# Attention with a routed expert layer on one Trainium2 core: mixing and output projection earlier in a half batch, both norms ahead of other VectorE work, and three of four heads of a group subtracted by ScalarE

## The chip, the cores and the metric

The kernel runs on one core of one Trainium2 chip. The metric is the device time of one execution in microseconds. Five engines work side by side, each in the order of its own instruction list: TensorE (PE; its weight loads are listed as PEld), VectorE (DVE), ScalarE (ACT), GpSimd (POOL) and SyncE (SP), which issues most DMAs. They meet through semaphores. An instruction that waits holds back everything behind it on its own engine.

## The reference

For 32 sequences of 256 tokens of width 128 (T = 256, D = 128), one attention layer (8 query heads in 2 groups, keys and values from latents of width 32, causal mask, softmax), then a norm, a mixing layer, a second norm, a router that picks 2 of 8 experts for each token, the expert layer and a last norm:

```python
scores = jnp.einsum('bqhrd,bkhd->bhrqk', q, k) * scale
scores = jnp.where(causal, scores, jnp.finfo(scores.dtype).min)
probs = jax.nn.softmax(scores, axis=-1)
y = jnp.einsum('bhrqk,bkhd->bqhrd', probs, v)
...
n = layer_norm(x, g1, be1)
x = res + n + (n @ mix_w + mix_b)
n = layer_norm(x, g2, be2)
probs = jax.nn.softmax(flat @ router_w, axis=-1)
topw, topi = jax.lax.top_k(probs, TOP_K)
...
h = jax.nn.silu(jnp.einsum('td,edf->tef', flat, w1) + b1)
y = jnp.einsum('tef,efd->ted', h, w2) + b2
```

## The kernel before

The program has three stages. The first (here: the attention stage) does attention, both norms, the mixing and the routing for all 32 sequences, and GpSimd writes each token's row into one queue for each expert in DRAM. The second takes 72 blocks of 256 queued rows through their expert. The third adds the two expert results of each token and does the last norm. The change lies in the first stage.

**Steps.** Each engine has a function `step(b)` that does its share of step b; `in_fours` (L69) writes out the first and the last steps and puts the rest, 16 steps from b = 12 to 27, in a loop. A step does pieces of several sequences: scores and softmax of b, the tail of attention of b-1 and b-2, the norms of b-2 and b-3, the router of b-4. A step has two halves.

**First half**, for group 1 of sequence b. PE: scores(b, 1), the transposes (fill) of group 0, keys, the values of (b-1, 1), queries, then transposes of x2 and of the centred a. DVE: maxima of scores(b, 1) (L1045, L1046), subtract (L1055, L1057), latents (L1070: ylT from the broadcast reciprocals), and in even steps route pieces 2 to 16, in odd ones 18 to 29. ScalarE: exp of two fills, the copy to k_sb, its part of the subtraction (L909), the copy to ys (L925), exp of the third fill, the copy to q_sb, and others.

**Second half.** PE: scores(b+1, 0), the fills of group 1, values(b, 0), the logits and v (L733, L737), mixed (L776: centred a times the mixing matrix), x_to_columns (L701) and project_out (L755: attention output projection, and every second step two small products for the routing). DVE: maxima and subtraction for scores(b+1, 0), reciprocals (L1064) of the softmax sums of b-1, router (L1080) of b-4, second_norm (x2 at L1102, statistics L1088 and L1091) of b-3, first_norm (a_sb at L1111, the same statistics lines) of b-2. Route pieces 0 and 1, or 17, open the next first half. ScalarE: exp of two fills, subtraction, ys, exp, v_sb and xT.

**The scores and the subtraction.** The scores of four heads fill four of the eight PSUM banks (the tile `scores`), so the next scores wait until both engines have subtracted. negm holds the negated maxima. DVE subtracts heads 0 to SUB_DVE[g] - 1 in two instructions, ScalarE each further head in two (256 and 128 columns).

**The reciprocals' way.** The softmax sums stand in another layout than their use. SP sends them from ys to DRAM and back (L376, L378), DVE takes reciprocals (L1064), SP sends these to DRAM (L381), waits until they are there, and reads them back broadcast over partitions in four DMAs (L386, tile rec_bc). latents of that sequence (L1070) wait for it in the next step's first half; its result ylT feeds project_out in the second.

**The ring of banks.** The other four banks pass round in the order of RING, one string for each half; `ring_free` lets an entry wait until the entry four places before it has been read, as `readers` lists.

**GpSimd** does for each step: cen (L529, from a and its mean), the factors of the old second norm (ve2, r2, mr2, nb2; L534 to L541), two or one queue writes (L513), the factors of the first norm (L544 to L548), x12, x1, x1c (L551 to L559), then three or two queue writes. second_norm waits for x1c; router needs r2.

Of the kernel before, what the change touches and what calls it, by code (L numbers as in the profile page):

```python
# [10 lines left out]
ALU = mybir.AluOpType  # L11
# [11 lines left out]
EXPERTS = 8  # L23
BLOCK = 2 * P
ROW = 132
SUB_DVE = (2, 2)


class Item:
# [51 lines left out]
def build(nc, x, wq, wk_down, wv_down, wk_up, wv_up, wo, g1, be1, mix_w, mix_b, g2, be2, router_w, w1, b1, w2, b2, out):  # L81
# [22 lines left out]
    with ExitStack() as ctx:  # L104
# [81 lines left out]
        ve1 = sb("ve1", [P, 2, QT], part=attention)  # L186
        rs1 = sb("rs1", [P, 2, QT], part=attention)
        ve2 = sb("ve2", [P, QT], part=attention)
        r2 = sb("r2", [P, QT], part=attention)
        mr2 = sb("mr2", [P, QT], part=attention)  # L190
        nb2 = sb("nb2", [P, QT], part=attention)
        x1 = sb("x1", [P, QT, D], part=attention)
# [115 lines left out]
        CONSTS = 28  # L308
        LAG = dict(before=2, after=8, first=3)

        RING = ("f0 f1 k pv f2 q x2t ct", "f0 f1 pv f2 v m1 xt wvo")
        RING = [(name, half) for half in range(2) for name in RING[half].split()]

        def readers(name, half, b):
# [134 lines left out]
        def _(pool):  # L449
# [68 lines left out]
            def step(b):  # L518
                even = b.parity == 0
                q = b.pair_shift(-4)  # L520
                if even:
                    fetch(q)
                c, old = b.shift(-3), b.shift(-4)
                if c.exists():

                    wait(pool, a_dve, c.n(A_DVE, 5))
                    wait(pool, ct_done, c.n(1))
                    wait(pool, a_pool, c.n(A_POOL))
                    pool.tensor_tensor(cen[:], a_sb[:], mv1[:, :, 0].unsqueeze(2).broadcast_to([P, QT, D]),  # L529
                                       ALU.subtract).then_inc(a_pool, 1)  # L530
                if old.exists():

                    wait(pool, b_dve, old.n(B_DVE, 6))
                    pool.tensor_scalar(ve2[:], mv2[:, :, 1], EPS, None, ALU.add, ALU.bypass).then_inc(b_pool, 1)  # L534
                    wait(pool, b_pool, old.n(B_POOL, 1))
                    wait(pool, z2_done, old.n(1))
                    pool.tensor_tensor(r2[:], ve2[:], half_neg[:, 0:QT], ALU.pow).then_inc(b_pool, 1)
                    wait(pool, b_pool, old.n(B_POOL, 2))
                    pool.tensor_tensor(mr2[:], mv2[:, :, 0], r2[:], ALU.mult).then_inc(b_pool, 1)
                    wait(pool, b_pool, old.n(B_POOL, 3))  # L540
                    pool.tensor_scalar(nb2[:], mr2[:], -1.0, None, ALU.mult, ALU.bypass).then_inc(b_pool, 1)  # L541
                enqueue(q, range(0, 2) if even else range(5, 6))
                if c.exists():
                    pool.tensor_scalar(ve1[:, 0], mv1[:, :, 1], EPS, None, ALU.add, ALU.bypass).then_inc(a_pool, 1)  # L544
                    pool.tensor_scalar(ve1[:, 1], mv1[:, :, 1], 1.0 + EPS, EPS * EPS, ALU.mult, ALU.add
                                       ).then_inc(a_pool, 1)
                    wait(pool, a_pool, c.n(A_POOL, 3))
                    pool.tensor_tensor(rs1[:].rearrange("p k t -> p (k t)"), ve1[:].rearrange("p k t -> p (k t)"),  # L548
                                       half_neg[:, 0:2 * QT], ALU.pow).then_inc(a_pool, 1)
                if old.exists():  # L550
                    pool.tensor_tensor(x12[:, bass.ds(old.n(QT), QT), :], x1[:], x2[:], ALU.add).then_inc(b_pool, 1)  # L551
                if c.exists():
                    wait(pool, a_pool, c.n(A_POOL, 4))
                    if old.exists():
                        wait(pool, b_pool, old.n(B_POOL, 5))
                    pool.tensor_tensor(x1[:], cen[:], rs1[:, 0].unsqueeze(2).broadcast_to([P, QT, D]),
                                       ALU.mult).then_inc(a_pool, 1)
                    wait(pool, a_pool, c.n(A_POOL, 5))
                    pool.tensor_tensor(x1c[:], x1[:], c1[:].unsqueeze(1).broadcast_to([P, QT, D]),  # L559
                                       ALU.add).then_inc(a_pool, 1)  # L560
                enqueue(q, range(2, 5) if even else range(6, 8))
# [35 lines left out]
        def _(pe):  # L597
# [203 lines left out]
            def step(b):  # L801
                scores(b, 1)
                fill(b, 0, 0)
                fill(b, 0, 1)
                keys(b.shift(1), b)
                values(b.shift(-1), 1, b)
                fill(b, 0, 2)
                queries(b.shift(1), b)
                x2_to_columns(b.shift(-4), b)
                centred_to_columns(b.shift(-3), b)  # L810

                scores(b.shift(1), 0)
                fill(b, 1, 0)
                fill(b, 1, 1)
                values(b, 0, b)
                fill(b, 1, 2)
                values_and_logits(b.shift(1), b.shift(-4), b)
                mixed(b.shift(-3), b)
                x_to_columns(b.shift(2), b)
                project_out(b.shift(-2), b.pair_shift(-3) if b.parity == 0 else None, b)  # L820
                if isinstance(b.group, int) and NB <= b.off < NB + EXPERTS * FT // 8:
                    fold_b1(b.off - NB)

# [58 lines left out]
        def _(act):  # L882
# [44 lines left out]
            def step(b):  # L927
                c, p = b.shift(1), b.shift(1).parity
                exps(b, 0, 0)
                exps(b, 0, 1)  # L930
                move(c, k_read, b, "k", 0, k_sb[:, p].rearrange("p g t -> p (g t)"), k_done, s_done, c.n(8, -8))
                subtract(b, 1)
                q = b.pair_shift(-3)
                if q.exists() and b.parity == 0:
                    wait(act, r_dve, q.n(R_DVE, 2))
                    nc.scalar.activation(expd[:], shifted[:], ACT.Exp).then_inc(r_act, 1)
                keep_values(b.shift(-1), 1, b)
                exps(b, 0, 2)
                move(c, q_read, b, "q", 0, q_sb[:, p].rearrange("p g t -> p (g t)"), q_done, s_done, c.n(8, -8))
                d = b.shift(-4)  # L940
                move(d, x2t_read, b, "x2t", 0, x2T[:], x2t_done, lg_done, d.n(1))
                d = b.shift(-3)
                move(d, ct_read, b, "ct", 0, cenT[:], ct_done, m1_done, d.n(1))
                d = b.shift(-4)
                if d.exists():
                    wait(act, b_pool, d.n(B_POOL, 4))
                    for t in range(QT):
                        ins = nc.scalar.activation(rows_all[:, bass.ds(d.n(QT, t), 1), 0:D], x2[:, t:t + 1], ACT.Identity,
                                                   bias=nb2[:, t:t + 1], scale=r2[:, t:t + 1])
                    ins.then_inc(z2_done, 1)  # L950

                exps(b, 1, 0)
                exps(b, 1, 1)
                subtract(b.shift(1), 0)
                keep_values(b, 0, b)
                exps(b, 1, 2)
                move(c, v_read, b, "v", 1, v_sb[:, p].rearrange("p t g l -> p (t g l)"), v_done, pv_done, c.n(8, -8))
                d = b.shift(2)
                move(d, xt_read, b, "xt", 1, xT[:], xt_done, v_done, d.n(1))
# [45 lines left out]
        def _(dve):  # L1005
# [66 lines left out]
            def router(c, b):  # L1072
                if c.exists():
                    if b.shift(1).exists():
                        wait(dve, v_read, b.shift(1).n(1, 1))
                    wait(dve, lg_done, c.n(1, 1))
                    wait(dve, b_pool, c.n(B_POOL, 2))
                    for t in range(QT):
                        at = 2 * GROUPS * LAT + t * EXPERTS
                        ins = v.scalar_tensor_tensor(logits[:, c.parity, t], ring("v", 1, b)[:, at:at + EXPERTS],  # L1080
                                                     r2[:, t:t + 1], rb[:], ALU.mult, ALU.add)
                    ins.then_inc(lg_read, 1)

            def stats(src, st, mv, done, value):
# [8 lines left out]
            def second_norm(c, b):  # L1093
                if c.exists():
# [6 lines left out]
                    for t in range(QT):  # L1101
                        v.scalar_tensor_tensor(x2[:, t], o[:, t * P:(t + 1) * P], rs1[:, 1, t:t + 1], x1c[:, t],  # L1102
                                               ALU.mult, ALU.add).then_inc(b_dve, 1)
                    stats(x2, st2, mv2, b_dve, lambda k: c.n(B_DVE, 2 + k))

            def first_norm(c, b):
                if c.exists():
# [2 lines left out]
                    wait(dve, a_pool, c.n(A_POOL, 3 - A_POOL))  # L1110
                    v.tensor_tensor(a_sb[:], ring("wvo", 1, b)[:, 0:T].rearrange("p (t d) -> p t d", t=QT),  # L1111
                                    xr[:, c.parity], ALU.add).then_inc(a_dve, 1)
                    stats(a_sb, st1, mv1, a_dve, lambda k: c.n(A_DVE, 1 + k))

            down8 = iota_down[:].unsqueeze(1).broadcast_to(small)
# [68 lines left out]
            def step(b):  # L1184
# [13 lines left out]

                maxes(b.shift(1), 0)
                subtract(b.shift(1), 0)  # L1200
                reciprocals(b.shift(-1))
                router(b.shift(-4), b)
                second_norm(b.shift(-3), b)
                first_norm(b.shift(-2), b)

            in_fours(dve, NB, step, **LAG)

# [130 lines left out]
```

## Time and profile before

| | us |
|---|---|
| Median of 3 runs (range) | 914.0 (912.45 to 915.15) |
| The profiled execution | 914.19 |
| Its span, first to last instruction | 912.4 |
| PE busy | 713.6 (78%) |
| DVE busy | 621.8 (68%) |
| ACT busy | 519.1 (57%) |
| POOL busy | 498.2 (55%) |

The profile page shows the span in 40 slices of 22.8 us; each digit is the busy share in tenths:

```profile
PE   5886999998989898989897650699999999992000
DVE  2443688888787878788887457376776777674564
ACT  1474667666665666666665121566666666761433
POOL 2001435676666665666667777255555555555453
PEclk9999999999999999999999755799999999997555
```

Slices 3 to 22 or so are the steps with scores, the weak ones after them the steps that only drain the pipeline and the planning of the expert blocks, slices 26 to 37 the expert blocks, and the last the final norm. PEclk is the share of its full clock that TensorE was granted. A row of a timeline gives the start, the time from the first to the last instruction of a merged run, engine and line, what is written from what, and in square brackets the idle time of the engine before it and what ended it.

### The profile page before, as it was taken

The page shows a single profiled execution, that of the slowest core. Times are in us where ns is not written, and L with a number is a line of the kernel's source. Part 1 is how long each engine was busy: PE and PEld are TensorE (multiplying, and loading weights), DVE is VectorE, ACT ScalarE, POOL GpSimd, SP SyncE. Part 2 cuts the span into 40 slices and gives each one's busy share as a digit, 9 for nine tenths or more (in the row PEclk, how much of TensorE's full clock was granted, in tenths as well). Part 3 has the DMA queues.
Part 4 walks back from the last instruction along what each step waited for, and adds up shares of the span by engine and source line. Part 5 has one row for each costly group of instructions (what it writes and reads, how often), then busy time and mean ns, then how long its engine had stood idle before and what let it go on. Part 6 is the DMA issues. An engine that isn't in the chain of part 4 may idle for free.

```text
span 912.4 us, 28775 instructions
## 1 busy us (share of the span) xinstructions
PE 713.6 (78%) x8257; PEld 620.2 (68%) x8258; DVE 621.8 (68%) x2211; ACT 519.1 (57%) x1295; POOL 498.2 (55%) x728
## 2 busy tenths in 40 slices
PE   5886999998989898989897650699999999992000
PEld 4665777776767676767676540699999999992000
DVE  2443688888787878788887457376776777674564
ACT  1474667666665666666665121566666666761433
POOL 2001435676666665666667777255555555555453
PEclk9999999999999999999999755799999999997555
DMA  4017111222121211212111103222222222222554
GB/s 122 19 27 232 50 38 45 68 57 62 48 63 49 59 54 51 56 55 56 54 56 49 45 24 95 61 77 76 68 79 73 79 69 71 71 75 75 172 174 138
DMA packets 95484, 65.99 MB, mean 72 GB/s; under 512 B 19779, under 2 KB 84906, under 8 KB 95417
## 3 DMA queue, kind: packets, MB, share of 16 engines
q1 hardware_dynamic: 86712, 48.09, 19.7%
q0 software_dynamic: 8704, 17.06, 5.7%
q8 instruction: 35, 0.57, 0.3%
q14 instruction: 33, 0.26, 0.1%
HBM read 41.18 MB, written 24.97 MB: 72 GB/s over the span
## 4 chain that ended last, share of the span: by engine, by line
PE 39%; DVE 20%; issue 17%; ACT 9%; POOL 7%; DMA 4%; SPq 2%; DVEq 1%; POOLq 0%; ACTq 0%
PE bank L863 13%; PE scores L851 4%; PE scores L852 4%; PE scores L853 4%; DVE negm L1046 3%; PE bank L670 3%; ACT diff L909 3%; POOL queue_scratch L513 2%; DVE st L1088 2%; DMA yv<-y_scratch 2%; PE scores L645 2%; PE bank L839 2%; PE bank L685 2%; ACT ys L925 2%; DVE x L1102 1%
## 5 line engine op out<-in xcount | busy, mean ns | idle before, releaser
L572 POOL DMA_INDIRECT y_scratch<-yb,dest x144 | 140.4, 975 | 121.6 <-DVE gate_b L1267 96.2
L899 ACT ACTIVATE probsT<-bank 128x512 f32<-128x512 f32 x192 | 110.7, 609 | 116.0 <-PE bank L670 116.0
L979 ACT ACTIVATE hT<-scores,b_cur 128x256 f32<-128x256 f32 x288 | 113.2, 475 | 76.8 <-PE scores L853 75.7
L863 PE MATMUL bank<-w_sb,hT 128*128 x1152 | 140.2, 275 | 0.0
L863 PEld LDWEIGHTS bank<-w_sb,hT 128*128 128x128 f32 x1152 | 134.2, 192 | 0.0
L670 PE MATMUL bank<-ident,diff 128*128 128x128 f32 x768 | 115.9, 289 | 7.5 <-DVE x L1102 7.4
L909 ACT ACTIVATE diff<-scores,negm 128x256 f32<-128x256 f32 (+1 forms) x256 | 86.8, 423 | 41.9 <-DVE negm L1046 41.9
L529 POOL TENSOR_TENSOR cen<-a_sb,mv 128x256 f32<-128x256 f32 x32 | 19.6, 612 | 160.8 <-DVE mv L1091 160.8
L1045 DVE TENSOR_REDUCE negm<-scores 128x4 f32<-128x1024 f32 x64 | 78.0, 1219 | 37.4 <-PE scores L655 36.8
L670 PEld LDWEIGHTS bank<-ident,diff 128*128 128x128 f32 x768 | 84.9, 145 | 24.1 <-issue 12.7
L851 PE MATMUL scores<-zT_hi,w_cur 128*128 128x256 f32 x288 | 87.7, 304 | 0.2
L852 PE MATMUL scores<-zT_lo,w_cur 128*128 128x256 f32 x288 | 81.9, 284 | 0.0
L853 PE MATMUL scores<-zT_hi,w_cur 128*128 128x256 f32 x288 | 81.4, 283 | 0.0
L513 POOL DMA_INDIRECT queue_scratch<-stage,slots x64 | 66.3, 1036 | 20.5 <-issue 20.5
L513 POOL DMA_INDIRECT queue_scratch<-rows_all,slots x64 | 65.5, 1024 | 20.4 <-issue 19.9
L645 PE MATMUL scores<-k_sb,q_sb 32*128 32x256 f32 x512 | 47.1, 436 | 33.3 <-ACT q_sb L919 31.2
L685 PE MATMUL bank<-probsT,v_sb 128*32 128x256 f32 (+1 forms) x1024 | 68.2, 339 | 2.3 <-DVE a_sb L1111 1.8
L1273 DVE CAST w_cur<-w_sb 128x512 fp32r x72 | 32.9, 457 | 51.3 <-ACT hT L979 32.5
L689 PE MATMUL bank<-probsT,ones_col 128*32 128x256 f32 (+1 forms) x1024 | 66.0, 330 | 0.0
L998 ACT ACTIVATE o_sb<-acc,nb,r 128x128 f32<-128x128 f32 x64 | 26.3, 482 | 58.1 <-POOL nb L591 58.1
L851 PEld LDWEIGHTS scores<-zT_hi,w_cur 128*128 128x128 f32 x288 | 55.4, 192 | 0.9 <-issue 0.6
L852 PEld LDWEIGHTS scores<-zT_lo,w_cur 128*128 128x128 f32 x288 | 55.7, 193 | 0.0
(197 smaller groups left out, 1723.9 us busy)
## 6 DMA issues: line engine op xcount, KB each, us to landing
xb<-queue_scratch SPq DMA_DIRECT2D x72, 132.0 KB, 2.2
rec_bc<-recips_scratch SPq DMA_DIRECT2D x128, 64.0 KB
yv<-y_scratch SPq DMA_DIRECT2D x32, 256.0 KB, 3.2
xq<-in_L_attn_x SPq DMA_DIRECT2D x32, 128.0 KB, 2.3
xr<-in_L_attn_x SPq DMA_DIRECT2D x32, 128.0 KB, 2.3
out<-o_sb SPq DMA_DIRECT2D x16, 256.0 KB, 2.2
y_scratch<-yb,dest POOLq DMA_INDIRECT x144
queue_scratch<-pad_rows SPq DMA_DIRECT2D x16, 132.0 KB, 2.7
```

The costliest lines, as they stand in the source:

```text
L513: pool.indirect_dma_start(out=queue_d, out_offset=bass.IndirectOffsetOnAxis(ap=slots[:, q.parity, k, t:t + 1], axis=0), in_=row, in_offset ...
L572: pool.indirect_dma_start(out=y_d, out_offset=bass.IndirectOffsetOnAxis(ap=dest[:, p, m:m + 1], axis=0), in_=yb[:, p, m, :], in_offset=Non ...
L670: ins = tr(o[:, r * P:(r + 1) * P], diff[:, g, r, at:at + P], ident[:])
L685: mm(o[LAT * r:LAT * (r + 1), at:T], v_sb[:, p, n, g, :], pt, start=first, stop=not first, skip_group_check=True)
L851: mm(o, hi, zT_hi[:, p], start=True, stop=False)
L852: mm(o, hi, zT_lo[:, p], start=False, stop=False)
L853: ins = mm(o, lo, zT_hi[:, p], start=False, stop=True)
L863: ins = mm(bank[4 + p][:, m * P:(m + 1) * P], hT[:, p, f, m * P:(m + 1) * P], w2_sb[:, bass.ds(e, 1), f, :].rearrange("p e d -> p (e d)"), ...
L899: nc.scalar.activation(probsT[:, g, f].rearrange("p r k -> p (r k)"), ring(f"f{f}", g, c)[:], ACT.Exp).then_inc(exp_done, 1)
L909: ins = nc.scalar.activation(diff[:, g, r, at:at + n], X[:, r, at:at + n], ACT.Identity, bias=negm[:, g, t, r:r + 1])
L979: nc.scalar.activation(hT[:, p, f, :], bank[2 * p + f // 2][:, (f % 2) * BLOCK:(f % 2 + 1) * BLOCK], ACT.Silu, bias=b1_cur[:, p, f:f + 1]) ...
L1045: v.tensor_reduce(negm[:, g, 1], X[:, :, 0:T], axis=AX.X, op=ALU.max, negate=True)
```

## The change

Five edits, all in the attention stage:

- PE does mixed and project_out right behind the first two fills of the second half, ahead of values(b, 0). The second string of RING follows: `m1 wvo` stand before `pv`, and `xt` is last.
- DVE does in the second half, behind the subtraction: x2 of second_norm, a of first_norm, then both statistics (`both_stats`), then reciprocals, then router. Before, it did reciprocals, router, second_norm with its statistics, first_norm with its statistics.
- r2 gets two buffers, by the parity of its sequence, since the router that reads it now stands behind the norm work.
- SUB_DVE goes from (2, 2) to (1, 1): DVE subtracts one head of four in each half, ScalarE three.

```diff
-SUB_DVE = (2, 2)
+SUB_DVE = (1, 1)
...
-        RING = ("f0 f1 k pv f2 q x2t ct", "f0 f1 pv f2 v m1 xt wvo")
+        RING = ("f0 f1 k pv f2 q x2t ct", "f0 f1 m1 wvo pv f2 v xt")
...
-        r2 = sb("r2", [P, QT], part=attention)
+        r2 = sb("r2", [P, 2, QT], part=attention)
...
                 fill(b, 1, 0)
                 fill(b, 1, 1)
+                mixed(b.shift(-3), b)
+                project_out(b.shift(-2), b.pair_shift(-3) if b.parity == 0 else None, b)
                 values(b, 0, b)
                 fill(b, 1, 2)
                 values_and_logits(b.shift(1), b.shift(-4), b)
-                mixed(b.shift(-3), b)
                 x_to_columns(b.shift(2), b)
-                project_out(b.shift(-2), b.pair_shift(-3) if b.parity == 0 else None, b)
...
                         v.scalar_tensor_tensor(x2[:, t], o[:, t * P:(t + 1) * P], rs1[:, 1, t:t + 1], x1c[:, t],
                                                ALU.mult, ALU.add).then_inc(b_dve, 1)
-                    stats(x2, st2, mv2, b_dve, lambda k: c.n(B_DVE, 2 + k))
...
+            def both_stats(c, old):
+                if old.exists():
+                    stats(x2, st2, mv2, b_dve, lambda k: old.n(B_DVE, 2 + k))
+                if c.exists():
                     stats(a_sb, st1, mv1, a_dve, lambda k: c.n(A_DVE, 1 + k))
...
                 maxes(b.shift(1), 0)
                 subtract(b.shift(1), 0)
+                second_norm(b.shift(-3), b)
+                first_norm(b.shift(-2), b)
+                both_stats(b.shift(-2), b.shift(-3))
                 reciprocals(b.shift(-1))
                 router(b.shift(-4), b)
-                second_norm(b.shift(-3), b)
-                first_norm(b.shift(-2), b)
```

## Rows read from the trace of the kernel before

**Rows 1.** Busy time by windows, three stretches: us, busy by engine (instructions), clock, DMA share, GB/s

```profile
core 0: us, PE busy (x) PEld busy (x) DVE busy (x) ACT busy (x) POOL busy (x), PEclk, DMA share, GB/s
126.31:211.87 85.56, 78.49 (x1123) 63.34 (x1123) 71.66 (x229) 58.64 (x149) 51.87 (x82) 1.00 0.20 54
211.87:453.28 241.41, 216.44 (x2992) 171.07 (x2993) 195.81 (x609) 156.32 (x394) 159.19 (x248) 0.99 0.20 55
453.28:481.37 28.09, 26.08 (x375) 21.10 (x375) 23.43 (x77) 19.52 (x51) 19.68 (x31) 1.00 0.18 51
```

**Rows 2.** Waits from 110 to 520 us: who waited for whom: us, times, longest

```profile
DVE logits L1080 <- ACT v_sb L919: 36.2, 26, 2.4
...
PE scores L645 <- ACT q_sb L919: 25.0, 26, 1.2
```

**Rows 3.** Timeline of all engines in one step of the loop: start, us, instruction

```profile
300.53 0.68 DVE L1070 TENSOR_TENSOR ylT<-rec_bc,ys 128x512 f32<-128x512 f32 x1
...
302.99 0.71 PE L645 MATMUL scores<-k_sb,q_sb 32*128 32x256 f32 x8 [0.98 <-ACT q_sb L919]
...
304.42 1.22 DVE L1045 TENSOR_REDUCE negm<-scores 128x4 f32<-128x1024 f32 x1
...
306.27 1.36 ACT L909 ACTIVATE diff<-scores,negm 128x256 f32<-128x256 f32 x4 [0.52 <-DVE negm L1046]
...
307.43 0.24 DVE L1064 RECIPROCAL recips<-sums 128x16 f32<-128x16 f32 x1
...
308.88 0.36 DVE L1080 SCALAR_TENSOR_TENSOR logits<-bank,r,rb 128x8 f32<-128x8 f32 x2 [1.21 <-ACT v_sb L919]
309.20 0.61 DVE L1102 SCALAR_TENSOR_TENSOR x<-bank,rs,x1c 128x128 f32<-128x128 f32 x2
...
309.34 1.73 SPq L386 DMA_DIRECT2D rec_bc<-recips_scratch  x4
...
309.86 0.71 PE L645 MATMUL scores<-k_sb,q_sb 32*128 32x256 f32 x8
...
312.27 1.23 DVE L1045 TENSOR_REDUCE negm<-scores 128x4 f32<-128x1024 f32 x1
...
315.16 0.68 DVE L1070 TENSOR_TENSOR ylT<-rec_bc,ys 128x512 f32<-128x512 f32 x1
```

**Rows 4.** Timeline of PE, the scores that follow

```profile
317.52 0.71 PE L645 MATMUL scores<-k_sb,q_sb 32*128 32x256 f32 x8 [1.06 <-ACT q_sb L919]
```

**Rows 5.** Groups by line and form, the loop's stretch: count, busy us, mean ns, idle

```profile
L1055 DVE TENSOR_TENSOR diff<-scores,negm 128x512 f32<-128x512 f32 x32 | 22.1, 692 | 4.6 <-DVE negm L1046 1.2
...
L1057 DVE TENSOR_TENSOR diff<-scores,negm 128x256 f32<-128x256 f32 x32 | 13.3, 415 | 0.0
```

**Rows 6.** Timeline near 500 us, where DVE waited for the broadcast

```profile
497.82 0.25 DVE L1064 RECIPROCAL recips<-sums 128x16 f32<-128x16 f32 x1 [1.15 <-DMA sums<-sums_scratch]
...
499.72 1.77 SPq L386 DMA_DIRECT2D rec_bc<-recips_scratch  x4
...
503.31 0.69 DVE L1070 TENSOR_TENSOR ylT<-rec_bc,ys 128x512 f32<-128x512 f32 x1 [0.55 <-DMA rec_bc<-recips_scratch]
```

**Rows 7.** Busy time by windows, one second half of the loop

```profile
226.89:234.99 8.10, 8.10 (x98) 6.45 (x99) 5.42 (x15) 5.03 (x12) 5.79 (x7) 0.79 0.13 33
```

**Rows 8.** Timeline of DVE in a written-out step

```profile
170.57 1.22 DVE L1045 TENSOR_REDUCE negm<-scores 128x4 f32<-128x1024 f32 x1 [0.20 <-PE scores L655]
...
173.37 0.24 DVE L1064 RECIPROCAL recips<-sums 128x16 f32<-128x16 f32 x1
```

**Rows 9.** Timeline of SP, the longest of six broadcast issues between 126 and 212 us

```profile
161.48 3.23 SPq L386 DMA_DIRECT2D rec_bc<-recips_scratch  x4
```

**Rows 10.** Timeline of DVE at the stall near 90 us

```profile
90.63 0.25 DVE L1064 RECIPROCAL recips<-sums 128x16 f32<-128x16 f32 x1 [10.74 <-DMA sums<-sums_scratch]
```

**Rows 11.** Timelines of DVE and POOL where the pipeline begins to drain

```profile
482.82 1.22 DVE L1045 TENSOR_REDUCE negm<-scores 128x4 f32<-128x1024 f32 x1
...
490.93 0.61 POOL L529 TENSOR_TENSOR cen<-a_sb,mv 128x256 f32<-128x256 f32 x1 [1.02 <-DVE mv L1091]
```

More of the change, by code:

```diff
@@ L536, in step @@
                     wait(pool, z2_done, old.n(1))
-                    pool.tensor_tensor(r2[:], ve2[:], half_neg[:, 0:QT], ALU.pow).then_inc(b_pool, 1)
+                    pool.tensor_tensor(r2[:, old.parity], ve2[:], half_neg[:, 0:QT], ALU.pow).then_inc(b_pool, 1)
                     wait(pool, b_pool, old.n(B_POOL, 2))
-                    pool.tensor_tensor(mr2[:], mv2[:, :, 0], r2[:], ALU.mult).then_inc(b_pool, 1)
+                    pool.tensor_tensor(mr2[:], mv2[:, :, 0], r2[:, old.parity], ALU.mult).then_inc(b_pool, 1)
                     wait(pool, b_pool, old.n(B_POOL, 3))
@@ L948, in step @@
                         ins = nc.scalar.activation(rows_all[:, bass.ds(d.n(QT, t), 1), 0:D], x2[:, t:t + 1], ACT.Identity,
-                                                   bias=nb2[:, t:t + 1], scale=r2[:, t:t + 1])
+                                                   bias=nb2[:, t:t + 1], scale=r2[:, d.parity, t:t + 1])
                     ins.then_inc(z2_done, 1)
@@ L1080, in router @@
                         ins = v.scalar_tensor_tensor(logits[:, c.parity, t], ring("v", 1, b)[:, at:at + EXPERTS],
-                                                     r2[:, t:t + 1], rb[:], ALU.mult, ALU.add)
+                                                     r2[:, c.parity, t:t + 1], rb[:], ALU.mult, ALU.add)
                     ins.then_inc(lg_read, 1)
```

## The prediction, made before the changed kernel ran

> **What bounds the kernel now.** I began with the stage table: the attention part runs to about 550 us, the expert blocks from 578 to 860, and nothing in the diff touches the second. Then three stretches of the attention by windows [rows 1]. L1070 runs once a step: 6 steps in 85.56 us (written out, 14.26 us a step), 16 in the loop's 241.41 us (15.09), 2 in 28.09 us (14.05). No engine fills them: in the loop PE works 90% and DVE 81%. So a ring of waits sets the step, and the waits [rows 2] name its idle joints: VectorE 36.2 us before the logits (for ScalarE's v_sb), TensorE 25.0 us before the scores (for q_sb).
>
> One step in order of time [rows 3, 4] shows the ring. DVE: maxima of scores(b+1, 0) at 304.42; subtraction; reciprocals at 307.43; then 1.21 us idle until v_sb is copied; logits 308.88; x2 309.20 and all norm work; only at 312.27 the maxima of scores(b, 1), although these scores began at 309.86 and take about 1 us. These late maxima delay ScalarE's subtraction, then ys, exp, q_sb, and so the scores at 317.52. The half that ends there took 7.66 us, the one before 6.87.
>
> **What the change removes.** Norms move ahead of the logits and mixing moves ahead of the values on PE, so DVE no longer idles 1.21 us inside the block. DVE's subtraction drops from two heads to one: 128x512 becomes 128x256 and 128x256 becomes 128x128. The two forms take 692 and 415 ns [rows 5]; the first saves 0.28, the second by the same slope 0.14, together 0.42 us a half (bounds 0.28 and 0.55, half of both). ScalarE gets two more ACTIVATEs: four take 1.36 us [rows 3], so +0.68 us a half.
>
> The rule table of the Trainium skill's page "ScalarE: Activation LUTs" (Rules for kernel authors) says that adds belong on VectorE, not on ScalarE. The rows agree on the price, 0.68 against 0.42 us. By that rule alone the move is a loss; its price is the third rival.
>
> **What it adds: a wait.** The diff also puts `reciprocals` behind both norms. Its result leaves for DRAM and comes back as rec_bc, and latents (L1070) needs it in the next first half, on the same in-order DVE, ahead of the route and the next maxima. How long is that trip? Where DVE really waited for it, at 497.82, it took 5.49 us until 503.31 [rows 6]: 1.90 to the first broadcast issue, 1.77 for four issues, 1.82 to landing and wake. In the loop the issues start 1.91 after the reciprocals and take 1.73 (307.43, 309.34; 15 of 16 steps 1.71 to 1.75) [rows 3]. So 5.5 us; bounds 5.2 (0.3 less landing) and 6.1. Today L1070 starts 7.73 us after the reciprocals, so the trip has 2.2 us of cover. The change spends it: the reciprocals come one norm block (2.9) later, less 0.42, while the first-half maxima come earlier.
>
> So the new ring, all on DVE and this trip, in the loop:
> - maxima to end of subtraction: 307.43 - 304.42 = 3.01, less 0.42: 2.59
> - both norms: 312.27 - 309.20 = 3.07, less 0.17 for the small route copy ahead of 312.27: 2.90. Their inputs are there: x1c was ready before, mixed and wvo now come right behind the first two fills. Putting a behind x2 before both statistics removes no DVE instruction, 0
> - trip: 5.5. Within it lie the reciprocal itself, router (0.32), a bit of route, maxima and subtraction of (b, 1); together about 3.4, so DVE should idle about 2 us here
> - latents and route until the next maxima: 304.42 - 300.53 = 3.89 [rows 3]
>
> Sum 14.88 against 15.09. PE and ScalarE fit inside: counted from the second-half maxima, subtraction and norms end at 5.5, reciprocals, router and route at 6.3, the maxima of (b, 1) at 8.2, ScalarE's subtraction at 10.3 (k_sb comes first, then 2.04), its ys, exp and q_sb at 11.9, scores at 13.6: 1.3 us of slack. Two halves of the loop stretch, such as 226.89 to 234.99 at a mean granted clock of 0.79, were 1.1 us longer than the usual 7.0 [rows 7]; the slack hides these. Loop: 16 x -0.21 = -3.3, of which 2.2 are these two halves.
>
> Written-out steps [rows 8]: 173.37 - 170.57 = 2.80 less 0.42 = 2.38; norms 2.7 (no loop overhead, estimate from the 2.90); latents and route 3.89 as above in even steps, shorter in odd ones (DVE idles 0.20 before 170.57, which ends an odd one), 3.6 taken. The four broadcast issues take longer here, up to 3.23 [rows 9], the six steps average 2.2, so the trip is 5.9. Sum 14.6 against 14.26: 6 x 0.3 = +1.9. The last three, against 14.05: +1.5.
>
> Once each:
> - First steps, no norms yet: DVE is on time already, so the third head only delays q_sb. At most 0.68 in each of four first halves; part lies in ScalarE's wait for PE's queries: +1.4.
> - The stall at 90.63: DVE waits 10.74 us for the sums while the expert weights load [rows 10]; behind it came both norms before the next maxima. Now they are done during the wait: -2.6 for the norms, +0.68 for the head: -2.0.
> - Drain: the last GpSimd chain starts with cen at 490.93, 8.11 us after the last second-half maxima at 482.82 [rows 11]. New: 2.38 + 2.7 + 0.4 (mv to cen) = 5.5 to 5.7. POOL stays busy from there to the end of the stage, so -2.4 is kept.
>
> The second buffer of r2 costs nothing: same instruction, other address. Ring order of banks: f2 now waits for exp f1, logits for x2 (0.4 us on PE), keys for the router; each falls inside the slack. SP issues the same DMAs; xr and xq queue behind the broadcast and go out later, a step ahead of their use: 0.
>
> Total: 1.4 - 2.0 + 1.9 - 3.3 + 1.5 - 2.4 = -2.9 us. The profiled execution took 914.19 (span 912.4, 1.8 around it), 0.2 above the median of 914.0. Forecast: **911.3 us**.
>
> **Rivals.**
> B, faster: the trip is hidden. If rec_bc is back within 5.1 us, ScalarE and PE set the step: 7.66 + 6.87 = 14.53 in the loop, and the written-out steps stay as they are. 16 x -0.56 + 1.4 - 2.0 - 2.4 = -12: 902. For it: late v_sb was the largest DVE wait. Against it: 5.49 measured, and DVE cannot pass latents.
>
> C, slower: the trip is longer than 5.5 in its new place. Xr beside it lands in over 2 us, and one loop row of 16 has 2.98 us of issues. It decides from 5.7 us on, where the ring reaches 15.09. At 6.0 in all 25 steps with norms: +12.5, 924. The Trainium skill's page "DMA: Bandwidth & Descriptors" (Latency and other measured facts) says that HBM answers much more slowly under high load. The stretch moves 55 GB/s [rows 1] before and after, which speaks against that as a cause.
>
> D, slower: ScalarE's third head sets the first half. It has its full price of 0.68 where the maxima do not start 0.6 us earlier; over 31 steps +20: 931. Against it: the norms no longer wait for v_sb, so maxima of (b, 1) start about 1 us earlier relative to their scores, as soon as they are complete.
>
> E: nothing moves, because the earlier mixing was already ready and PE's order is otherwise full: 914.
>
> **How the numbers follow.** Forecast 0.60 (own range 907 to 916), B 0.16, C 0.15, D 0.06, E 0.03. Range 903 to 921: the forecast's whole range, the partial forms of B (trip of 5.2) and of C (5.8). What can be told from no change is 0.3%, 2.7 us: below 911.3 faster. The forecast stands on that edge; its 0.60 splits 0.27 faster, 0.29 same, 0.04 slower. With B 0.43 faster, with E 0.32 same, with C and D 0.25 slower.
>
> **What would show it.** In the waits of the changed kernel: the 36.2 us before the logits gone; in its place a DVE wait at latents for DMA rec_bc, about 2 us a step in some 25 steps, 5.5 us behind the reciprocals. Steps of 14.9 us in the loop and near 14.6 before it. In the first half, maxima within 0.3 us of complete scores in odd and even steps. ScalarE subtraction 2.0 us instead of 1.36. DVE busy down by 62 x 0.42 = 26 us. The stall near 90 us followed at once by maxima. Wrong would be: no wait for rec_bc and steps under 14.6 (B); a distance of over 5.7 us (C); a wait of PE for q_sb above 1 us with the maxima no earlier (D).

## The result: 932.2 us where 911.3 was forecast, and the profile after

| | before | after |
|---|---|---|
| Median of 4 runs each (range) | 914.6 (912.45 to 915.67) | 932.2 (929.71 to 934.74) |
| Ratio, with its 95% interval | | 1.0196 (1.0158 to 1.0234) |
| The profiled execution, its span | 914.19, 912.4 | 930.6, 928.8 |

The kernel became 1.96% slower, outside the range of 903 to 921 and on the other side of no change. From the profile page of the changed kernel, busy time of the engines and the chain that ended last:

```profile
PE 717.2 (77%) x8257; PEld 626.7 (67%) x8258; DVE 609.6 (66%) x2211; ACT 557.1 (60%) x1423; POOL 496.5 (53%) x728
...
PE 39%; DVE 20%; issue 14%; DMA 11%; ACT 6%; SPq 5%; POOL 4%; DVEq 1%; POOLq 0%; ACTq 0%
```

DVE gave up 12.2 us of work and ScalarE took 38.0 more, but the time lies in no engine's work. DMA's share of the chain went from 4% to 11%. The same stretches as in [rows 1], now in the changed kernel (stretch, us, busy time and instructions of each engine, granted clock, DMA share, GB/s), then one half near the stall, and two stretches around one first half of the loop:

```profile
129.19:220.30 91.11, 78.65 (x1122) 63.33 (x1123) 69.60 (x227) 65.53 (x173) 50.25 (x82) 1.00 0.18 52
220.30:468.20 247.90, 217.77 (x2992) 175.05 (x2993) 188.46 (x610) 175.96 (x458) 161.39 (x248) 0.97 0.19 54
468.20:498.41 30.21, 26.25 (x375) 21.11 (x375) 23.44 (x75) 21.94 (x59) 19.90 (x31) 1.00 0.18 47
...
98.54:107.88 9.34, 9.34 (x98) 8.22 (x99) 4.95 (x17) 5.14 (x14) 0.61 (x1) 0.67 0.06 14
...
323.30:325.20 1.90, 1.90 (x34) 1.61 (x34) 0.00 (x0) 0.37 (x1) 1.21 (x4) 0.50 0.10 31
323.29:332.31 9.02, 8.01 (x89) 6.20 (x89) 6.31 (x16) 6.01 (x16) 6.88 (x12) 0.82 0.23 67
```

With the instructions equal, every stretch is longer: 15.18 us a step written out (was 14.26) and 15.49 in the loop (was 15.09). By stage, beside the terms of the sum (the last scores of all, of a first half, begin at 505.73 and end the fourth stage; they began at 488.19 before):

| stage | forecast | measured on the span |
|---|---|---|
| up to the written-out steps (first steps and stall) | -0.6 | +2.9 |
| six written-out steps | +1.9 | +5.6 |
| 16 steps of the loop | -3.3 | +6.5 |
| last steps with scores | +1.5 | +2.6 |
| the rest (drain) | -2.4 | -1.1 |
| sum | -2.9 | +16.4 |

The longest waits of DVE and of PE among the steps, 110 to 530 us (who waited for whom, us, times, longest):

```profile
DVE ylT L1070 <- DMA rec_bc<-recips_scratch: 37.3, 24, 4.0
...
DVE negm L1045 <- PE scores L655: 32.5, 24, 2.7
...
PE bank L701 <- DVE ranks L1150: 11.9, 8, 1.9
...
PE bank L701 <- DVE mv L1091: 4.8, 4, 1.3
```

The first answers [rows 2] as forecast: the 36.2 us before the logits are gone (2.1 us are left), and 37.3 us of waiting for the broadcast reciprocals stand in their place. The wait of DVE for the scores and the two before L701 were in no step of the forecast. Both rows of L701 are one wait, 16.7 us in 12 steps: in each of the twelve the copy of the ranks (L1150) ends 0.10 to 0.13 us before L701 starts, also in the four that the view puts down to L1091. The timeline shows where it comes from, two steps of the loop in order of time (start, us, engine, line, out<-in, and in brackets the idle time before it and what ended it):

```profile
302.44 1.23 DVE L1045 TENSOR_REDUCE negm<-scores 128x4 f32<-128x1024 f32 x1 [0.49 <-PE scores L655]
...
304.92 0.60 DVE L1102 SCALAR_TENSOR_TENSOR x<-bank,rs,x1c 128x128 f32<-128x128 f32 x2
...
307.38 0.25 DVE L1064 RECIPROCAL recips<-sums 128x16 f32<-128x16 f32 x1
...
312.65 0.69 DVE L1070 TENSOR_TENSOR ylT<-rec_bc,ys 128x512 f32<-128x512 f32 x1 [1.44 <-DMA rec_bc<-recips_scratch]
...
317.06 1.23 DVE L1045 TENSOR_REDUCE negm<-scores 128x4 f32<-128x1024 f32 x1
...
318.92 1.98 ACT L909 ACTIVATE diff<-scores,negm 128x256 f32<-128x256 f32 x6 [1.08 <-DVE negm L1046]
...
319.55 0.60 DVE L1102 SCALAR_TENSOR_TENSOR x<-bank,rs,x1c 128x128 f32<-128x128 f32 x2
...
320.40 0.47 DVE L1088 BATCH_NORM_STATS2 st<-x 128x6 f32<-128x128 f32 x2
...
322.01 0.25 DVE L1064 RECIPROCAL recips<-sums 128x16 f32<-128x16 f32 x1
...
322.55 0.21 DVE L1150 COPY ranks<-bank 128x64 f32<-128x64 f32 x1
322.89 0.47 PE L701 MATMUL bank<-ident,xq 128*128 128x128 f32 x2 [1.40 <-DVE ranks L1150]
323.29 1.24 PE L645 MATMUL scores<-k_sb,q_sb 32*128 32x256 f32 x8
...
325.29 1.23 DVE L1045 TENSOR_REDUCE negm<-scores 128x4 f32<-128x1024 f32 x1 [2.53 <-PE scores L655]
...
327.77 0.68 DVE L1070 TENSOR_TENSOR ylT<-rec_bc,ys 128x512 f32<-128x512 f32 x1
...
...
333.52 1.22 DVE L1045 TENSOR_REDUCE negm<-scores 128x4 f32<-128x1024 f32 x1 [0.90 <-PE scores L655]
```

The step from 302.44 to 317.06 is the forecast ring: subtraction, norms, reciprocals, the way through DRAM, latents, route. It took 14.62 us (forecast 14.88). The next, from 317.06 to 333.52, took 16.46; it begins in the second half of an even b and is called an even step here. Here PE stands still for 1.40 us ahead of x_to_columns (L701), until DVE has copied the routing ranks (L1150; L1146 in the kernel before). The copy itself takes 0.21 us; it is late because it opens the next first half, behind norms, reciprocals and router. The scores behind it begin at 323.29, and their maxima at 325.29.

This wait comes from one entry of RING. The second string puts `xt` last, four places behind `wvo`, so it has the bank of `wvo`, and project_out's bank in an even step has a second reader: `readers` adds the ranks copy, route piece 17. In the old order that bank was next used by an entry of the following first half, and the copy was early enough.

The stall of the first steps, timeline of SP, DVE and PE in the changed kernel:

```profile
67.75 0.34 SPq L381 DMA_DIRECT2D recips_scratch<-recips  x1
...
71.02 1.71 SPq L386 DMA_DIRECT2D rec_bc<-recips_scratch  x4
...
73.24 0.47 SPq L394 DMA_DIRECT2D w_sb<-in_L_ffn_w  x1
...
92.71 0.25 DVE L1064 RECIPROCAL recips<-sums 128x16 f32<-128x16 f32 x1 [11.12 <-DMA sums<-sums_scratch]
92.88 1.16 DVE L1045 TENSOR_REDUCE negm<-scores 128x4 f32<-128x1024 f32 x1
...
98.54 1.24 PE L645 MATMUL scores<-k_sb,q_sb 32*128 32x256 f32 x8 [0.68 <-ACT q_sb L919]
```

The maxima now follow the reciprocals at once, as forecast. But the reciprocals run at 92.71 where [rows 10] had them at 90.63, so the next scores begin at 98.54 against 98.64 before, and the half that they open takes 9.34 us at a granted clock of 0.67, against 6.54 at 1.00.

### The profile page after: what moved, and what is told of

Read it like the earlier page. It is cut to its first block, busy times and chain, and to the rows that moved or that the text cites. A ratio compares the mean times of both kernels' runs of the same rounds, so it can differ in the third digit from the quotient of the medians.

```text
span 928.8 us, 28875 instructions
## 1 busy us (share of the span) xinstructions
PE 717.2 (77%) x8257; PEld 626.7 (67%) x8258; DVE 609.6 (66%) x2211; ACT 557.1 (60%) x1423; POOL 496.5 (53%) x728
## 4 chain that ended last, share of the span: by engine, by line
PE 39%; DVE 20%; issue 14%; DMA 11%; ACT 6%; SPq 5%; POOL 4%; DVEq 1%; POOLq 0%; ACTq 0%
PE bank L863 14%; DMA rec_bc<-recips_scratch 4%; PE scores L851 4%; PE scores L852 4%; PE scores L853 4%; ACT diff L909 4%; DMA recips_scratch<-recips 3%; SPq L386 3%; PE bank L670 3%; PE scores L645 3%; DVE st L1088 2%; DMA yv<-y_scratch 2%; DVE negm L1046 2%; POOL queue_scratch L513 2%; PE bank L711 2%
## 5 line engine op out<-in xcount | busy, mean ns | idle before, releaser
L909 ACT ACTIVATE diff<-scores,negm 128x256 f32<-128x256 f32 (+1 forms) x384 | 126.6, 433 | 43.6 <-DVE negm L1046 43.6
L670 PEld LDWEIGHTS bank<-ident,diff 128*128 128x128 f32 x768 | 86.0, 146 | 16.4 <-issue 12.5
L645 PE MATMUL scores<-k_sb,q_sb 32*128 32x256 f32 x512 | 49.0, 452 | 36.0 <-ACT q_sb L919 33.0
L645 PEld LDWEIGHTS scores<-k_sb,q_sb 32*128 32x128 f32 x512 | 22.3, 194 | 49.8 <-issue 49.7
```

The source lines that it names most:

```text
L645: mm(X[:, r, 0:T], q_sb[lat, p, g, P:T], k_sb[lat, p, g, :], start=True, stop=False, skip_group_check=True)
L670: ins = tr(o[:, r * P:(r + 1) * P], diff[:, g, r, at:at + P], ident[:])
L909: ins = nc.scalar.activation(diff[:, g, r, at:at + n], X[:, r, at:at + n], ACT.Identity, bias=negm[:, g, t, r:r + 1])
```

## The experiments

Three reasons stood against each other: X, the wait of x_to_columns (the entry `xt`) for the ranks copy as a ring beside the trip; T, the trip of the reciprocals, from which the rest follows; and D, the third rival of the prediction, ScalarE's third head (the expectations call it H). Every kernel was timed against the kernel before on its own chip (913.8, 913.2 and 913.4 us in the three groups; 914.6 beside the changed kernel), so differences of medians between groups are good to 1 or 2 us; the ratios are the safer measure.

| kernel | us | ratio (95%) | a step of the loop |
|---|---|---|---|
| e1_recips_first | 921.4 | 1.0095 (1.0067 to 1.0124) | 15.10 |
| e2_ranks_early | 931.3 | 1.0175 (1.0141 to 1.0210) | 15.30 |
| e3_recips_ranks | 895.2 | 0.9805 (0.9781 to 0.9829) | 14.07 |
| e4_two_heads | 942.9 | 1.0317 (1.0299 to 1.0336) | 16.04 |
| b1_one_head | 952.3 | 1.0430 (1.0405 to 1.0455) | 16.27 |
| b2_dve_order | 993.8 | 1.0867 (1.0808 to 1.0927) | 17.85 |
| e8_recips_mid | 897.3 | 0.9820 (0.9790 to 0.9850) | 14.12 |
| e5_two_heads_new_order | 879.7 | 0.9632 (0.9613 to 0.9652) | 13.60 |
| e6_heads_1_2 | 878.4 | 0.9620 (0.9602 to 0.9637) | 13.51 |
| e9_heads_1_3 | 879.0 | 0.9617 (0.9594 to 0.9641) | 13.51 |
| e7_no_ranks_early | 902.4 | 0.9868 (0.9839 to 0.9898) | 14.47 |

### e1: the reciprocals first again

```diff
                 subtract(b.shift(1), 0)
+                reciprocals(b.shift(-1))
                 second_norm(b.shift(-3), b)
                 first_norm(b.shift(-2), b)
                 both_stats(b.shift(-2), b.shift(-3))
-                reciprocals(b.shift(-1))
```

> The changed kernel with the reciprocals put back directly behind the subtraction, ahead of both norms; nothing else. Theory T (the trip of the reciprocals is what costs): the DVE wait for rec_bc (37.3 us in 24 times) is gone, second-half maxima start within 0.3 us of complete scores, and the time falls by more than 15 us, to 905 to 915. Theory X (TensorE's wait for the copy of the ranks, in every second step, and the lowered clock behind it, are what cost): the rec_bc wait goes, but PE's wait before L701 stays at more than 1 us in every second step and halves of 9 us remain, 920 to 930. Theory H (ScalarE's third head costs): nothing to gain from either, 925 to 932.

Measured: 921.4 us, 10.9 less than the changed kernel. Waits of PE among the steps:

```profile
PE bank L701 <- DVE ranks L1150: 10.2, 8, 1.5
PE bank L701 <- DVE mv L1091: 4.4, 4, 1.2
```

The wait for rec_bc is down to 2.2 us. The loop's step is that of before all the same (15.10 against 15.09), the written-out ones stay above (14.82 against 14.26), and the wait for the ranks copy stays almost whole (it was 11.9 and 4.8): the trip is not all of it.

### e2: the ranks copy early

```diff
-                else:
-                    route(q, 17, 18)
                 maxes(b, 1)
...
                 first_norm(b.shift(-2), b)
+                if even:
+                    route(q, 17, 18)
                 both_stats(b.shift(-2), b.shift(-3))
```

> The changed kernel with the copy of the ranks taken half a step earlier: in the even step's second half, directly behind a of first_norm, where its product has just been made; the reciprocals stay behind the norms. Theory X: PE's wait for the ranks (11.9 us in 8 times in the waits) and the halves with lowered clock behind it go, 912 to 918, the time that the prediction's ring gives. Theory T: the rec_bc wait takes the place, 925 to 932. Theory H: 925 to 932.

Measured: 931.3 us, 1 less than the changed kernel, within the noise of both; X had expected 912 to 918 and missed. Timeline of DVE:

```profile
322.32 1.22 DVE L1045 TENSOR_REDUCE negm<-scores 128x4 f32<-128x1024 f32 x1
...
332.61 0.69 DVE L1070 TENSOR_TENSOR ylT<-rec_bc,ys 128x512 f32<-128x512 f32 x1 [2.11 <-DMA rec_bc<-recips_scratch]
...
336.99 1.23 DVE L1045 TENSOR_REDUCE negm<-scores 128x4 f32<-128x1024 f32 x1
...
351.71 1.22 DVE L1045 TENSOR_REDUCE negm<-scores 128x4 f32<-128x1024 f32 x1
```

The quiet steps show the trip's ring by itself: 14.67 and 14.72 us. But the mean is 15.30. The trip took 5.8 to 6.9 us in 5 of the 16 steps of the loop. Counted from second-half scores, 13 steps took 14.54 us on the mean and three 17.5 to 19.8, each with a first half at a lower granted clock. Waits from 110 to 520 us, PE at 278.94, and the window of the longest of these halves:

```profile
DVE ylT L1070 <- DMA rec_bc<-recips_scratch: 62.3, 27, 3.7
...
PE bank L733 <- DVE x L1102: 14.1, 13, 2.6
...
278.94 0.61 PE L733 MATMUL bank<-rgc,x2T 128*128 128x8 f32 x4 [2.45 <-DVE x L1102]
...
280.80:290.89 10.09, 9.05 (x89) 6.77 (x89) 5.79 (x18) 6.14 (x17) 7.29 (x13) 0.73 0.27 67
```

The first was 33.3 over the same window in the changed kernel. There the late scores of the even steps had mostly covered the trip (no wait stands before the L1070 at 327.77), so taking them away uncovered it. The second shows what a long trip does in the new order of banks: the maxima come late, x2 behind them too, and PE, whose logits now need the bank that x2 reads, waits 2.45 us at 278.94. The half behind that ran at 0.73. So the trip alone, without the wait for the ranks, makes a kernel of 931 us.

### e3: both

The edits of e1 and e2 together.

> Both of the two former edits: reciprocals ahead of the norms, ranks copied in the even step. If T and X are two separate rings that hide each other, this gains more than the sum of the two singles: halves of 7.5 and 6.5 us (14.0 a step in the loop, 13.9 before it), 893 to 902. If one of them alone is the cause, it is within 3 us of that single.

Measured: 895.2 us, inside X's 893 to 902. It is the decisive run: one repair gives 11 us, the other 1, both 37 (by the ratios 9, 2 and 36). Windows, the loop:

```profile
213.18:438.30 225.12, 207.91 (x2993) 168.16 (x2993) 183.28 (x609) 175.32 (x458) 159.06 (x248) 1.00 0.21 59
```

PE's busy time fell by 9.9 us with equal instructions, and the mean granted clock rose from 0.97 to 1.00. From e2 to e3 nothing but the place of the reciprocals differs, and that is worth 36 us here, though only 11 next to the late ranks. No half of e3's loop shows a lower clock. How much of the gain is the clock and how much the waits, no run separates.

### e4 and b1: the heads by themselves

```diff
-SUB_DVE = (1, 1)
+SUB_DVE = (2, 2)
```

on the changed kernel is e4; the opposite edit on the kernel before is b1.

> The changed kernel with two heads of four subtracted by DVE again, as before the change; orders as in the changed kernel. Theory H (the third head on ScalarE costs 0.68 us a first half, net of 0.42 us on DVE): faster than the changed kernel by 6 us or more, below 926. Theories T and X (a ring through DVE sets the step): DVE's part of the ring grows by 0.35 us a half, so it is slower than the changed kernel by 3 to 15 us, 935 to 947.

> The kernel before, all orders as before, only the number of heads changed: DVE subtracts one of four, ScalarE three. In the old order ScalarE's subtraction is in the ring in both halves (it delays v_sb, on which DVE waits, and q_sb, on which TensorE waits): 0.68 twice a step less what DVE gives back, 925 to 945. If instead DVE alone were the bound, it would gain 0.42 us a half: 895 to 908. If the third head's price is a cause of the changed kernel's loss, this run is slower than before.

Measured: e4 942.9, 10.7 above the changed kernel: ScalarE's third head is a gain there, and D falls as the reason of the loss. Up to the written-out steps D holds: e4 is there at 124.06, the changed kernel at 129.19. b1 952.3, 39 above the kernel before and beyond the 945 that had been expected at most. Waits of DVE in b1:

```profile
DVE logits L1080 <- ACT v_sb L919: 63.4, 25, 3.0
```

This wait was 36.2 [rows 2]. In the old order ScalarE's head delays v_sb, DVE stands in front of the logits, and behind them stand both norms and the next maxima. So the head's price is paid on the ring in both halves: 1.18 us a step in the loop (16.27 against 15.09), near twice the 0.62 that ScalarE's part grew by. Nine halves of that loop ran at 0.79, where two did before. In the changed order DVE's chain is in the ring, and the same edit takes work off it.

### b2: DVE's new order alone

The kernel before with both_stats and DVE's order as in the change (and r2 in two buffers), but PE's old order and two heads.

> The kernel before with VectorE's new order alone (x2, a, both statistics, reciprocals, router, with r2 double); TensorE's order and two heads for DVE as before. Theory T with the old order of TensorE: a now waits for project_out at the end of TensorE's half, the reciprocals start later still, and DVE waits for rec_bc in every step: 935 to 960. If VectorE's order alone is harmless (the loss lies in TensorE's new order and the heads), 908 to 920.

Measured: 993.8, against 935 to 960 expected. Waits of DVE:

```profile
DVE a_sb L1110 <- PE bank L755: 48.5, 25, 3.1
...
DVE ylT L1070 <- DMA rec_bc<-recips_scratch: 44.1, 26, 2.4
```

a now stands in front of the reciprocals and waits for project_out, which is PE's last work of the half. Then the trip starts late and is not covered. DVE's order needs PE's early project_out; without it, it costs 80 us. PE's order alone was not tried, since by the program it could not end: the logits' bank would wait for x2, which DVE would do only behind the router that waits for the logits.

### e7: only the ranks copy back in its late place

e6 (below) without the early ranks copy.

> The 878.4 us kernel (reciprocals ahead of the norms, heads 1 and 2) with the copy of the ranks back in the odd step's first half: the wait of x_to_columns for it alone. Theory X: PE waits for the ranks in every second step, with a lowered clock behind some of these waits: 893 to 908. If the wait for the ranks only costs where DVE is late from the trip, 878 to 884.

Measured: 902.4 us against 878.4 for e6: 24 us for where a 0.21 us copy stands. Waits of PE:

```profile
PE bank L701 <- DVE ranks L1150: 9.0, 8, 1.4
...
PE bank L701 <- DVE mv L1091: 4.2, 4, 1.3
```

Together 13.2 us are PE's wait for the copy. The rest is not followed step by step; four first halves behind such a wait took 8.5 to 8.6 us at 0.80, and the granted clock of the loop is 0.98 against 1.00.

### e8: how late the reciprocals may be

As e3, but the reciprocals behind x2, a and the ranks copy, ahead of both statistics.

> Ranks copied early, the reciprocals behind x2, a and the ranks copy but ahead of both statistics: they stand about 1.3 us behind the place that gave 895, and 1.4 us ahead of the place that gave 931. If a trip of 5.5 us closes a ring with DVE, its length is 14.9 less 1.4, below the 14.07 of the other ring: the position costs nothing until the ring is the longer one, 894 to 899. If each microsecond of delay costs by itself, it lies half way, 909 to 917.

Measured: 897.3 us, 2 above e3, the intervals overlap. The wait for rec_bc is 20.1 us (19 times) where e3 has 5.8 (10 times), and a step is 14.12 against 14.07. So x2 and a ahead of the reciprocals (0.85 us, 319.55 to 320.40 in the changed kernel) are covered. The statistics (1.61 us, to 322.01) are not: moved behind the reciprocals, as they are here, they give 34 us against e2. That is the form of two rings of which the longer one sets the step: the first 0.85 us of delay cost nothing beyond the noise, and somewhere in the next 1.61 us the trip's ring becomes the longer one. The place in between was not run.

### e5, e6 and e9: the heads in the repaired order

On e3, SUB_DVE is (2, 2), (1, 2) and (1, 3). The first number is that of group 0, subtracted in the second half, the second that of group 1, subtracted in the first half.

> The fourth kernel's opposite base: reciprocals ahead of the norms and ranks copied early, and DVE subtracts two heads of four again. If with both new waits gone ScalarE's chain to q_sb sets the first half (7.5 us with three heads, 6.9 to 7.0 with two), the third head costs about 0.5 us a step: 878 to 888. If VectorE with its 0.35 us more a half has become the bound, the two heads lose: 900 to 915.

> As the last one, but DVE takes two heads only for the scores subtracted in the first half (group 1), where q_sb hangs on ScalarE's subtraction, and one in the second half. If both engines matter, this is the best of the three: 875 to 886. If DVE is bound, between the one-head and the two-head kernel: 895 to 905.

> The 878.4 us kernel with three heads for DVE in the first half (heads 1 and 3). If ScalarE's chain to q_sb still sets the first half (7.0 us, while TensorE's own work is about 6.5), it gains up to 0.4 us a step: 866 to 875. If DVE or TensorE is the bound by now: 877 to 890.

Measured: 879.7, 878.4 and 879.0. Windows of e6, the loop:

```profile
206.82:422.94 216.12, 204.53 (x2992) 168.57 (x2993) 186.23 (x608) 166.58 (x426) 160.30 (x248) 1.00 0.21 61
```

Two heads back on DVE give 15.5 us (e3 to e5), and whether the second half has one head or two hardly matters (e5, e6). Two heads in the second half and one in the first was not run. e9 was expected at 866 to 875 if ScalarE were the bound; it is not, since ScalarE's busy time fell by 8.8 us in the loop with no change of the step (13.51). PE is at 95% of the loop in e6. e6 is 3.8% faster than the kernel before and, by the two ratios, 5.7% faster than the change.

## Why the prediction was wrong, by its own steps

**The step that failed** is the sentence on the ring order of banks: f2, logits and keys get new waits, "each falls inside the slack". Two things in it were wrong. x_to_columns, which had changed its place in the same string, is missing; its new wait was to be read from `readers` (the second reader of `wvo` in even steps, behind four blocks of DVE work in the next half), and it held PE for 0.95 to 1.91 us in each of the 12 even steps between 129 and 480 us. And the logits' wait for x2, put at 0.4 us, reached 2.6 us where a trip was long (e2, 14.1 us in 13 waits).

**A second step failed with it:** "the slack hides these", said of halves at a lower granted clock. The forecast counted 2.2 of its -3.3 us in the loop on that. The runs show that such halves are not hidden, and that there are more of them: five in the changed kernel's loop, each 1.3 to 1.6 us longer than one of 7.5, all behind PE's wait for the ranks; three in e2's loop, all behind other waits of PE.

Naming the missed wait alone does not put the forecast right: e2 is without it and took 931.3 us, not 911.

- **Loop, -3.3 forecast, +6.5 measured.** The trip's ring was right in its place, and in quiet steps in its size: 14.62 us against 14.88. Its terms, from the timeline above: maxima to end of subtraction 2.48 (2.59 forecast), norms 2.46 (2.90), trip 5.27 (5.5), latents to maxima 4.41 (3.89); the second and the last miss by half a microsecond each and cancel, which is luck. Counted from second-half maxima, six of the eight odd steps took 14.6 to 14.75 us and two 15.5 and 16.1, with trips of 5.7 and 6.5. Three even steps took 15.1 to 15.3 with PE's wait and full clock behind it, five 16.5 to 16.7 with a half at 0.81 to 0.84 behind it. So of the 9.8 us by which the loop missed, about 4 are the wait for the ranks itself (8 x 0.5), 7 the lowered clock (5 x 1.4) and 2 the two long trips, less 3 for the shorter ring. That split is read from one trace and not from an experiment. In the experiments the ranks' ring alone makes 15.10 (e1), the trip with its scatter 15.30 (e2), both together 15.49, and 14.07 without either.
- **Written-out steps, +1.9 against +5.6.** 14.6 forecast, 15.18 measured, all at full clock; e3 has 13.92, e1 14.82, e2 15.64. Here the size of the trip was wrong too: 5.6 to 6.8 us, 6.1 on the mean, where 5.9 had been taken, and 6.3 on the mean in e2. With it the three even steps took 15.0 to 17.3 us, the odd ones 13.9 to 14.1.
- **First steps and stall, -0.6 against +2.9.** The term 0 for SP's DMAs failed. SP is in order and waits for the reciprocals' way: their write to DRAM at 67.75 was followed by the broadcast at 71.02, 3.3 us later (1.6 before), w_sb was issued at 73.24 instead of 71.42, and what DVE waits for in the stall came 2.1 us later than in [rows 10]. From the reciprocals to the next scores the changed kernel then needed 5.83 us against 8.01, so the norm work done ahead of the wait gave the 2 us that were forecast, and the later end of the stall took them back. What made the stage longer is the half from 98.54: 9.34 us at 0.67 against 6.54. The head's price was too small as well: 5.1 us up to 129.19 by e4, where 1.4 and 0.68 had been taken.
- **Last steps, +1.5 against +2.6, and drain, -2.4 against -1.1.** Signs right, sizes off. Neither was followed further.
- **The price of the head.** DVE's saving was 0.40 us a half as forecast (0.42). The forms in the loop of the changed kernel, for [rows 5]:

```profile
L1055 DVE TENSOR_TENSOR diff<-scores,negm 128x256 f32<-128x256 f32 x32 | 13.6, 425 | 3.9
...
L1057 DVE TENSOR_TENSOR diff<-scores,negm 128x128 f32<-128x128 f32 x32 | 9.0, 281 | 0.0
```

ScalarE's part went from 1.36 to 1.98 us, 0.62 more. DVE's total fell by 12.2 us only, where 26 were forecast, although the subtraction fell by 25.7. The growth stands in the small routing instructions (route pieces): their durations sum to 99.3 us before and 115.5 after with the same work. Why is open.

**The rivals.** B fell for this kernel, as the trip was not hidden. Where it is (e1), the wait for the ranks still holds the loop at 15.10; where both are gone (e3), the step is 14.07, shorter still than B's 14.53. C had more of the truth than its 0.15: its sign, a distance of over 5.7 us, came in 10 of the 24 steps that waited for rec_bc, and e2, where the trip is the only one of the two rings left, lost as much as the whole change. What C lacks is the lowered clock and the wait for the ranks. D fell in the changed order (-10.7 us for the third head) and holds in the two others: +39 in the old, +15.5 in the repaired. E fell too, as the time moved. The rule of the Trainium skill's page "ScalarE: Activation LUTs" (Rules for kernel authors), that adds go to VectorE, agrees with b1 and with e3 against e5, and disagrees with e4: there the measurement decides, as DVE's chain was the ring.

**What would show it** came out for the logits wait, the rec_bc wait, the first maxima behind the stall and ScalarE's 1.98 us. Maxima of a first half came 1.2 to 1.4 us after the start of their scores in 12 of the loop's 16 steps and 1.6 to 2.0 in four, whose scores ran at the lower clock. Means of 14.9 and 14.6 a step did not come out. DVE's busy time fell by 12.2 us, not 26.

**What stays open.** Why the granted clock falls after some of PE's waits and not after others; what of the two rings' cost is waiting and what is clock; why some trips are long; and the growth of the routing work on DVE.

## What to carry to other kernels

When an entry moves in a ring of shared buffers, write down for every entry, also those that keep their code, whose buffer it now has and where each of that buffer's readers stands in its engine's order; the conditional reader is the one that is missed. Two rings of waits of nearly one length hide each other: repairing one gave 1 or 11 us here and both gave 37, so a repair that shows nothing is not yet refuted. Which engine should have a piece of work depends on whose chain is in the ring, and the answer turned twice here (+39, -11, +16 us for the same head). And a ring summed from quiet rows is a lower bound: here 7 of the 16 steps of the loop had a long trip or a half at a lower clock, and the quiet ones kept to the sum.

## What the runs showed of the hardware

- After the 1.40 us in which PE waited for the ranks copy, its granted clock from 323.30 to 325.20 was 0.50 (the level of 1.2 GHz), and that whole half 9.02 us at 0.82. Five of the 16 first halves of the loop went so, each about 1.5 us longer than a half of 7.5 at full clock. In the other three even steps the wait was as long (1.26 to 1.46 us) and the clock stayed at 1.00. So a short wait can cost more than itself; the runs only show that the low clock followed the wait, not that it must.
- The way of the reciprocals through DRAM and back, with SP's four issues, takes 5.2 to 5.8 us in most steps of the loop and 6.0 to 6.9 us in single ones, at much the same traffic (52 to 54 GB/s in the changed kernel, 54 and 55 before).
- One queue's wait shifts loads that have nothing to do with it: in the changed kernel SP stood 3.3 us between the write of the reciprocals and their broadcast, with 1.82 us later issue of w_sb, 2.1 us later end of the stall.
